# Last stage with channels on partitions, and eight down slabs made ternary there

### What does this kernel compute?

```python
def act_quant(x):        # 8 bits, one scale per token
    scale = 128. / clip(max(abs(x), axis=-1), 1e-5)
    return clip(round(x * scale), -128, 127) / scale
def weight_quant(w):     # ternary, one scale per matrix
    scale = 1. / clip(mean(abs(w)), 1e-5)
    return clip(round(w * scale), -1, 1) / scale
def ffn(x):              # x [.., 2048]; w_gate, w_up [8192, 2048]; w_down [2048, 8192]
    h = silu(act_quant(x) @ weight_quant(w_gate).T) * (act_quant(x) @ weight_quant(w_up).T)
    return act_quant(fwht(h) / sqrt(8192)) @ weight_quant(w_down).T
xn = layernorm(x)
out = x + attention(xn) * silu(ffn(xn))
```

### Which lines change?

In the last stage the second Hadamard factor is computed with the constant matrix as the stationary operand, so that its output has channels on partitions, tokens along the free axis. The maximum per token is taken over the groups on VectorE (`zmx`, one column per token), brought to tokens on partitions by a matmul with the identity, turned into scales, and brought back to all partitions by a matmul of ones with a diagonal matrix; quantization multiplies by that matrix from PSUM. The transposes go; ScalarE writes the quantized bf16 values into a ring of nine groups. The first and the last half group of a block go bank by bank, and each bank's SiLU waits for its own bank. Slabs 48 to 55 of the down matrix are no longer made ternary in the gate/up loop but in the last stage beside its first block, and slabs 56 to 63 are loaded after them in one load of 2 MB by GpSimd's queue. The mean of the absolute down weights is formed one iteration later (`OT` 27). The diff, cut:

```diff
-OT = 26
+OT = 27
+NY = 9
+NLATE = 8
+GLATE = 6
+NTER = 64 - NLATE
...
         def wd_items(oc):
             if oc < OT:
                 return range(ND * oc // OT, ND * (oc + 1) // OT)
-            return range(ND + 64 * (oc - OT - 1) // (62 - OT), ND + 64 * (oc - OT) // (62 - OT)) if OT < oc < 63 else range(0)
+            if OT < oc < 63:
+                return range(ND + NTER * (oc - OT - 1) // (62 - OT), ND + NTER * (oc - OT) // (62 - OT))
+            return range(0)
...
-                if NG - 1 <= m < 2 * NG - 1 - GRES:
+                if NG - 1 <= m < NG - 1 + GLATE - GRES:
...
+            gpsimd.wait_ge(z2_mm, 4)
+            for i in range(NLATE):
+                if i >= 2:
+                    gpsimd.wait_ge(wl_q, i - 1)
+                gpsimd.dma_start(out=wdr[:, i % 2, :], in_=WdT[8 * GLATE + i]).then_inc(ld_wl[i % 2], 16)
+            gpsimd.wait_ge(wl_q, NLATE)
+            gpsimd.dma_start(out=wd8e[:], in_=wd_scr[:, AC - QG:AC, :]).then_inc(ld_wd8[NG - 1], 16)
...
-                    for k in range(4):
-                        q = hb * 4 + k
-                        ps = pzw[hb][:, k * 128:(k + 1) * 128]
-                        mm(ps, z1r[:, m % 3, q, 0, :], sh64[:], True, False)
-                        t = mm(ps, z1r[:, m % 3, q, 1, :], sh64[:], False, True)
-                    t.then_inc(z2_mm, 1)
-
-            def transp(w, g):
...
+                    mm(ps, sh64[:], z1r[:, m % 3, 4 * hb:4 * hb + 4, 0, :], True, False)
+                    mm(ps, sh64[:], z1r[:, m % 3, 4 * hb:4 * hb + 4, 1, :], False, True).then_inc(z2_mm, 1)
+
+            def max_to_tokens(w):
+                tensor.wait_ge(zm_rdy, w + 1)
+                mm(pq[w % 2][:, 0:128], zmx[:], sid32[:], True, True).then_inc(zm_mm, 1)
+
+            def scale_to_rows(w):
+                tensor.wait_ge(zs_rdy, w + 1)
+                mm(pq[w % 2][:, 128:256], ones32[:], zmg[:], True, True).then_inc(zs_mm, 1)
+
+            def down(w, g, half):
+                if half == 0:
+                    tensor.wait_ge(t_ev, w * NG + g + 1)
+                    if w == 0 and GLATE <= g < NG - 1:
+                        tensor.wait_ge(wl_q, 8 * (g - GLATE) + 8)
+                    elif w == 0 and g >= GRES:
+                        tensor.wait_ge(ld_wd8[g], 16)
+                ks = range(4 * half, 4 * half + 4)
+                by_bank = (g, half) in ((0, 0), (NG - 1, 1))
...
+            for w in range(NW):
+                late = 6 if w == 0 else 0
+                if w + 1 < NW and late == 0:
+                    second(w + 1, 0)
+                for s in range(2 * NG):
+                    down(w, s // 2, s % 2)
                     if w + 1 < NW:
-                        transp(w + 1, g)
-                    if w + 2 < NW:
-                        second(w + 2, g)
+                        if 0 <= s + 1 - late < NG:
+                            second(w + 1, s + 1 - late)
+                        if s == (13 if w == 0 and late > 3 else 11 if w == 0 else 8):
+                            max_to_tokens(w + 1)
+                        if s == (14 if w == 0 and late > 3 else 12 if w == 0 else 9):
+                            scale_to_rows(w + 1)
...
             def quant(w, g):
-                m = w * NG + g
-                after(vq.at(vector.tensor_scalar(z2[:, g, :], z2[:, g, :], zsc[:, w % 2:w % 2 + 1], 127.0,
-                                                 ALU.mult, ALU.min)))
-                if m >= 2:
-                    vector.wait_ge(t_tr, m - 1)
-                vector.tensor_scalar(qst[:, g % 2, :], z2[:, g, :], MAGIC, -MAGIC, ALU.add, ALU.add).then_inc(z_q, 1)
...
+                rows = z2[:, g, :].rearrange("p (q t) -> p q t", q=QG)
+                scale = pq[w % 2][:, 128:256].rearrange("p (o t) -> p o t", o=1).broadcast_to([128, QG, 128])
+                after(vq.at(vector.tensor_mul(rows, rows, scale)))
+                vector.tensor_scalar(z2[:, g, :], z2[:, g, :], 127.0, MAGIC, ALU.min, ALU.add).then_inc(z_q, 1)
...
+            def ternary_late(i):
+                vector.wait_ge(wl_sgn, i + 1)
+                vector.scalar_tensor_tensor(wd8[:, 8 * GLATE - NRES + i, :], wdr[:, i % 2, :], thrB[:, 2:3], wsl[:],
+                                            ALU.is_gt, ALU.min, saturate=False).then_inc(wl_q, 1)
...
             def silus(w):
-                scalar.wait_ge(d_mm, w + 1)
                 scalar.wait_ge(z_s2, w + 1)
                 for n in range(4 * w, 4 * w + 4):
-                    if n >= 2:
-                        scalar.wait_ge(d_mul, n - 1)
+                    scalar.wait_ge(d_mm, n + 1)
+                    if n >= 3:
+                        scalar.wait_ge(d_mul, n - 2)
...
+                scalar.activation(y2T[:, m % NY, :, :], z2[:, g, :].rearrange("p (q t) -> p q t", q=QG), AF.Identity,
+                                  bias=nmag[:, 0:1]).then_inc(t_ev, 1)
...
+            def sign_late(i):
+                scalar.wait_ge(ld_wl[i % 2], 16 * (i // 2 + 1))
+                if i:
+                    scalar.wait_ge(wl_q, i)
+                scalar.activation(wsl[:], wdr[:, i % 2, :], AF.Sign, bias=thrB[:, 2:3]).then_inc(wl_sgn, 1)
...
+            for g in range(6):
+                z_evict(0, g)
+            sign_late(0)
+            z_evict(0, 6)
+            z_evict(0, 7)
+            sign_late(1)
             t_evict(0, 0)
             t_evict(0, 1)
...
```

More of the change, by code:

```diff
@@ L90, in sems @@
             return [sem(f"{nm}{i}") for i in range(n)]
-        sid = sbt("sid", [128, 128], BF16)
-        sh128 = sbt("sh128", [128, 128], BF16)
+        sid32 = sbt("sid32", [128, 128], F32)
+        ones32 = sbt("ones32", [128, 128], F32)
+        nmag = sbt("nmag", [128, 1], F32)
         sh64 = sbt("sh64", [128, 128], BF16)
@@ L111, in build_program @@
         md128 = sbt("md128", [128, 1], F32)
-        zmx = sbt("zmx", [128, NG], F32)
         zm1 = sbt("zm1", [128, 1], F32)
@@ L120, in build_program @@
         fx = ExitStack()
-        ones32 = sbt("ones32", [128, 128], F32, fx)
+        sh128 = sbt("sh128", [128, 128], BF16, fx)
         iaT = sbt("iaT", [128, DC, S], BF16, fx)
@@ L127, in build_program @@
         ph = ExitStack()
-        sid32 = sbt("sid32", [128, 128], F32, ph)
+        sid = sbt("sid", [128, 128], BF16, ph)
         khT = sbt("khT", [128, SA], BF16, ph)
@@ L210, in build_program @@
         ph = ExitStack()
-        wd8 = sbt("wd8", [128, AC - NRES, D], F8, ph)
+        wd8 = sbt("wd8", [128, AC - NRES - QG, D], F8, ph)
+        pw = ExitStack()
+        wdr = sbt("wdr", [128, 2, D], F32, pw)
+        pw.close()
+        wd8e = sbt("wd8e", [128, QG, D], F8, ph)
+        pw = ExitStack()
+        wsl = sbt("wsl", [128, D], BF16, pw)
+        pw.close()
+        sil = sbt("sil", [128, 3, 512], F32, ph)
         z1r = sbt("z1r", [128, 3, QG, 2, 128], BF16, ph)
         z2 = sbt("z2", [128, NG, 1024], F32, ph)
-        qst = sbt("qst", [128, 2, 1024], BF16, ph)
-        y2T = sbt("y2T", [128, AC, 128], BF16, ph)
-        sil = sbt("sil", [128, 2, 512], F32, ph)
+        y2T = sbt("y2T", [128, NY, QG, 128], BF16, ph)
+        zmx = sbt("zmx", [128, 128], F32, ph)
+        zmg = sbt("zmg", [128, 128], F32, ph)
         sx = sbt("sx", [128, 2, 2, 512], F32, ph)
@@ L221, in build_program @@
         pzw = [pst(f"pzw{i}", [128, 512], F32, pp) for i in range(2)]
-        pt = [pst(f"pt{i}", [128, 1024], BF16, pp) for i in range(2)]
+        pq = [pst(f"pq{i}", [128, 512], F32, pp) for i in range(2)]
         pp.close()
@@ L252, in build_program @@
         z2_mm, z2_ev, z_q, z_s2 = sem("z2_mm"), sem("z2_ev"), sem("z_q"), sem("z_s2")
-        t_tr, t_ev, d_mm, d_silu, d_mul, o_rdy = (sem("t_tr"), sem("t_ev"), sem("d_mm"), sem("d_silu"),
+        ld_wl, wl_sgn, wl_q = sems("ld_wl", 2), sem("wl_sgn"), sem("wl_q")
+        zm_rdy, zm_mm, zs_rdy, zs_mm = sem("zm_rdy"), sem("zm_mm"), sem("zs_rdy"), sem("zs_mm")
+        t_ev, d_use, d_mm, d_silu, d_mul, o_rdy = (sem("t_ev"), sem("d_use"), sem("d_mm"), sem("d_silu"),
                                                   sem("d_mul"), sem("o_rdy"))
@@ L265, in wd_items, with ternary_slab @@
                 return range(ND * oc // OT, ND * (oc + 1) // OT)
-            return range(ND + 64 * (oc - OT - 1) // (62 - OT), ND + 64 * (oc - OT) // (62 - OT)) if OT < oc < 63 else range(0)
+            if OT < oc < 63:
+                return range(ND + NTER * (oc - OT - 1) // (62 - OT), ND + NTER * (oc - OT) // (62 - OT))
+            return range(0)
+        def ternary_slab(j):
+            return j if j < 8 * GLATE else j + NLATE
         def slabs_a(i):
@@ L368, in ldwd @@
                         sync.wait_ge(wd_q, k - 2 - ND)
-                sync.dma_start(out=wdraw[:, k % 3, :], in_=WdT[KD + k if k < ND else k - ND]).then_inc(ld_wd[k % 3], 16)
+                sync.dma_start(out=wdraw[:, k % 3, :], in_=WdT[KD + k if k < ND else ternary_slab(k - ND)]).then_inc(ld_wd[k % 3], 16)
             def stz1(oc):
@@ L386, in sync_prog @@
```

(218 more changed lines are left out.)

### What does the profiler show before the change?

How to read it: one execution, slowest core, us unless ns; L and a number is a source line. 1 busy time by engine, 2 the same in 40 slices (tenths; PEclk the granted TensorE clock), 3 DMA queues, 4 the chain that set the end, 5 groups by cost and what they waited for, 6 DMA issues and landing times.

```text
span 2405.3 us, 34889 instructions; the slowest of 8 cores (2385.1 to 2405.3 us)
## 1 busy us (share of the span) xinstructions
PE 2097.3 (87%) x12452; PEld 1076.7 (45%) x12452; DVE 1402.1 (58%) x1383; ACT 1345.2 (56%) x1337; POOL 58.0 (2%) x110
## 2 busy tenths in 40 slices
PE   3547879999897999999899999889957899999995
PEld 2334436666543444444344444334434555555442
DVE  6854555666434666666698888787744533443410
ACT  5765449999764666666566666666633322222210
POOL 0000000000000000000000000000000000100110
PEclk8667999999998999999999999999978999999997
DMA  7997968999685899999899999999957333333221
GB/s 230 269 279 275 246 244 257 304 289 304 248 282 189 276 291 294 289 280 286 277 277 292 288 286 300 288 297 299 307 148 271 114 97 107 110 98 109 69 79 36
DMA packets 150441, 558.20 MB, mean 232 GB/s; under 512 B 11520, under 2 KB 77184, under 8 KB 96640
## 3 DMA queue, kind: packets, MB, share of 16 engines
q1 hardware_dynamic: 141152, 511.91, 67.7%
q0 software_dynamic: 9120, 44.05, 8.2%
HBM read 512.93 MB, written 60.82 MB: 239 GB/s over the span
## 4 chain that ended last, share of the span: by engine, by line
PE 54%; DMA 18%; DVE 10%; ACT 9%; issue 7%; SPq 1%; DVEq 0%; ACTq 0%; POOL 0%; POOLq 0%
PE pd L456 18%; PE pu L456 9%; PE pg L456 8%; DMA wdraw<-WdT 8%; PE pwo L456 5%; DMA wraw<-WgT 4%; PE psS L456 4%; ACT attnU L1097 3%; PE pav L456 3%; DMA wraw<-WuT 3%; PE pzw L456 2%; DVE wd8s L908 2%; PE pz L456 1%; PE pt L648 1%; DVE yv L938 1%
## 5 line engine op out<-in xcount | busy, mean ns | idle before, releaser
L456 PE MATMUL pg<-iaT,wt 128*128 128x512 bf16 x2048 | 454.9, 380 | 16.4 <-DVE wt L885 15.9
L456 PE MATMUL pu<-iaT,wt 128*128 128x512 bf16 x2048 | 461.4, 384 | 0.0
L885 DVE SCALAR_TENSOR_TENSOR wt<-wraw,thrB,wsg 128x2048 fp8e4<-128x2048 f32 x128 | 297.2, 2348 | 50.4 <-ACT wsg L1128 46.7
L456 PEld LDWEIGHTS pg<-iaT,wt 128*128 128x128 fp8e4 x2048 | 200.7, 98 | 260.4 <-issue 21.4
L456 PEld LDWEIGHTS pu<-iaT,wt 128*128 128x128 fp8e4 x2048 | 202.9, 99 | 249.0 <-issue 13.4
L456 PE MATMUL pd<-wd,y2T 128*128 128x512 fp8e4 x1280 | 282.1, 379 | 0.0
L1128 ACT ACTIVATE wsg<-wraw,thrB 128x2048 bf16<-128x2048 f32 x128 | 252.5, 1996 | 38.1 <-DMA wraw<-WuT 21.9
L1097 ACT ACTIVATE attnU<-psS,ksc 128x1024 bf16<-128x1024 f32 x256 | 263.3, 1113 | 9.5 <-PE psS L456 7.1
L1187 ACT COPY y2T<-pt 128x1024 bf16<-128x1024 bf16 x64 | 64.0, 1012 | 310.6 <-PE pt L648 310.6
L965 DVE TENSOR_REDUCE zmx<-z 128x1 f32<-128x1024 f32 x64 | 77.8, 1219 | 217.9 <-ACT z L1196 217.9
L456 PEld LDWEIGHTS pd<-wd,y2T 128*128 128x128 bf16 x1280 | 123.8, 98 | 142.7
(11 more groups left out here) (132 smaller groups left out, 2185.7 us busy)
## 6 DMA issues: line engine op xcount, KB each, us to landing
wraw<-WgT SPq DMA_DIRECT2D x126, 1024.0 KB, 13.1
wraw<-WuT SPq DMA_DIRECT2D x126, 1024.0 KB, 13.3
wdraw<-WdT SPq DMA_DIRECT2D x108, 1024.0 KB, 12.8
z_scr<-z1st SPq DMA_DIRECT2D x64, 512.0 KB, 10.2
z1r<-z_scr SPq DMA_DIRECT2D x64, 512.0 KB, 4.0
wraw<-WdT SPq DMA_DIRECT2D x20, 1024.0 KB, 7.8
wd_scr<-wd8s SPq DMA_DIRECT2D x40, 256.0 KB, 6.4
wd<-wd_scr SPq DMA_DIRECT2D x5, 2048.0 KB, 18.5
```

Source lines behind the costliest of these rows:

```text
L456: return tensor.matmul(out, w, x, start=start, stop=stop, skip_group_check=skip)
L885: vector.scalar_tensor_tensor(wt[:, oc % 2, mi, :, :], wraw[:, sl, :], thrB[:, mi:mi + 1], wsg[:, mi, :], ALU.is_gt, ALU.min, saturate=Fal ...
```

### How long did it take before?

| what | value |
|---|---|
| time, median of 3 runs | 2418.09 us (2409.49 to 2463.7) |
| profiled execution, its own time | 2406.81 us |
| its span (slowest core) | 2405.3 us |
| PE / DVE / ACT busy | 2097.3 / 1402.1 / 1345.2 us |
| moved by DMA | 558.20 MB, mean 232 GB/s |

### What was expected?

Transfers were taken to bound the gate/up loop from about 1255 us, PE the last stage once its first block has started. 2418 - 27 (loop) - 47 (last stage: 42 plus about 5) gave about 2344 us, range 2305 to 2380.

### What happened to the run time?

The kernel now needs 2.5% less time.

The changed kernel takes 2351.55 us (median of four executions) where the kernel before took 2413.79 us beside it. The ratio is 0.9752, with a 95% interval of 0.9717 to 0.9787: faster by 2.5%, 62 us between the medians. The profiled execution took 2350.54 us, its span 2349.0 us on core 0; before, the slowest was core 1. In the views PE is TensorE, PEld its weight loads, DVE VectorE, ACT ScalarE, POOL GpSimd; `pd` are the sums of the down matmuls, `pzw` the output of the second Hadamard factor, `pq` the two small matmuls for maxima and scales, `sil` the SiLU.

The account below looks back on a forecast made before the run.

Parts of the forecast that it names:

- The loop: Gate/up loop: eight slabs leave it, 10.5 MB or 36 us at 292 GB/s, counted as 27 us less.
- The transposes: Last stage: the transposes of 64 groups go, 64 x 0.45 = 29 us less.
- two small matmuls: Last stage: two per block, for the maxima and the scales, give back about 3 us.
- The block ends: Last stage: finishing banks one by one lets SiLU run under remaining matmuls, about 2.3 us at seven block ends, 16 us.
- The new VectorE work: Last stage: scaling becomes a two-tensor product, about 1.22 us with a PSUM operand, still fitting under some 62 us of PE.
- The first block: Last stage: about 5 us more gained from its idle time and the earlier first bank; eight slabs ready in 60 to 70 us.
- The forecast of the slower side: First block grows by about 50 us, slabs passing singly at 17.5 us; kernel about 2430 us; chance of slower 0.03.

Follow-up runs that it names:

- the slabs late in the freer order: Changed kernel, eight slabs still late, but block 1's second Hadamard from the first half group on and its quantization before block 0 ends: 2364.0 us, ratio 0.9702.

### Why was the prediction right on the time and wrong on the first block?

**The main cause.** The kernel became faster by 2.5% (2413.79 to 2351.55 us) through the new order of the last stage. With channels on partitions the transposes go, the waits at the block ends are gone too, and a steady block went from 68.4 to 62.6 us, in which TensorE idles no longer. The last stage's changes without the move, with all slabs made ternary in the gate/up loop and the first block in the order of the later ones (the layout alone, from here on), measured 0.975 of the kernel before (0.967 to 0.983); the whole change measured 0.9752. The move of the eight slabs added nothing to that as it was placed: it took 27.5 us out of the loop, and the slabs and the order of work made for them put 26 us back into the last stage (593.0 us against 566.5 us for the layout alone).

The steady blocks are not all that the layout alone wins. Its stretch of down matmuls is 58 us shorter than before (497.6 against 555.6 us), and 24.5 us of that lie in the first block, 67.8 us in place of 92.3. Before, TensorE did the second Hadamard of two blocks there, with waits of 13.1 us for ScalarE to take the results out of PSUM in between; now it prepares one block ahead and idles 1.9 us. The changed kernel got only part of this: 11.5 us in the first block, less 5.6 us lost in the second.

**The loop, forecast 27 us less: right, 27.5.** It was held by transfers (DMA busy all the time, 292 GB/s), and 10.5 MB less, the traffic of eight slabs, is 36 us at that rate; some iterations then ran at TensorE's pace, which from 1180 to 1406 us was busy 225.97 of 226 us. With the slabs made ternary in the loop again it was 22 and 27 us longer in two kernels whose loops are the same program, and 33 us longer on another chip, there against the slabs late in the freer order. So the kind of gain was foreseen, and that it came within half a microsecond of a rough count is luck. That the granted clock is not behind it is seen from its value, 0.98 of full speed before and 0.97 after in the same 100 us.

Where TensorE did not set the pace, the loop ran at the rate of its transfers, 281 to 297 GB/s while the DMA engines' share stood at 0.97 to 1.01. The Trainium skill's "HBM Reference", section "Specifications (TRN2)", gives about 358 GB/s per core with both cores of a pair streaming. No stretch read here reached that (the highest slice of the two pages of the profile is 307 GB/s), and the measured rate decides, for the mix of large weight loads and small stores of this loop.

**The transposes, forecast 29 us: right.** The eight transposes of a group, 0.45 us together, are gone from all 64 groups, and the steady block is nothing but down matmuls, second Hadamard (0.86 us in place of 0.89) and two small matmuls of 0.22 us; these make some 3 us over all blocks, as forecast.

**The block ends, forecast 16 us from finishing the banks one by one: the amount is there, the reason is mostly another.** The wait of some 2.4 us per block is gone, but with that order of matmuls undone a block grew by only 0.7 us, and the kernel took 0.979 of the time before (0.972 to 0.986). The rest is left to the third SiLU buffer, the wait per bank, or both. The trace before points to the buffers: with two of them, the fourth SiLU of a block began only when VectorE had taken its product of the second, and TensorE's run of 29 matmuls at 2053.88 us followed it:

```profile
2052.27 0.69 DVE sx L970
...
2053.05 0.70 ACT sil L1182
```

Buffers and waits were not tried one by one, so which of them it is stays open.

**The new VectorE work, forecast to fit under a block: right for steady blocks.** The product that reads PSUM took 1.216 us, as the nearest row had it (1.224). What the forecast overlooked is the maximum: taken for each of 128 tokens over eight channels it took 1.89 us for the same 1024 values, where one result for all of them took 1.22 us before. VectorE was busy 38.4 of 63 us in a steady block, so this hid there. The Trainium skill's "VectorE: DVE Perf Modes", section "The perf-mode tier table (the rule you actually need)", says that a product of two tensors runs at the lowest rate with a PSUM operand, while a product with a scalar in SBUF may run at twice that. The trace agrees in direction, 1.216 us in place of 0.746, 1.6 times as long.

**The first block: wrong, and this is the step that failed.** With "about 5 us more from the first block's idle time" the last stage was to win 47 us; it won 30. The 17 us between are in the main two things. The down matmuls started 6.9 us later than before; 4 of these the layout alone has too (40.9 us from the loop to the first down matmul against 36.9), so they are the layout's own, and the other 3 came with the slabs. And in place of 5 us less, TensorE idled 5 us more in the first two blocks, 18.4 against 13.1 us.

The forecast took two loads in flight at 12.8 us each, with sign and ternary behind them, 60 to 70 us for eight slabs, ready when TensorE arrives. The loads landed in 8.3 us, yet the eight slabs took 85 us, about 9 us each once under way, because each passes through sign, a single sign buffer and ternary, between quantizations and evictions in program order. Even so they were in time: the last was ternary at 1853.6 us, and TensorE came to them at 1858.0. What cost time was ScalarE's program order: it took block 1's second Hadamard out of PSUM only behind the signs of the slabs, and TensorE waited 7.1 us for that in the first block.

And the forecast did not see the order of work that made room for the slabs. Block 1's second Hadamard comes so late that its scales are known only when block 0's matmuls end. Then eight quantizations of 1.93 us stand one after another; the last SiLUs of block 0 stand behind evictions and residuals that wait for them, and TensorE waits 7.7 us for its banks.

Three runs price the two: with the slabs put back and that order kept, the stretch of down matmuls fell from 520.6 to 512.8 us; with the order freed as well, to 497.6; with the slabs late and the order freed, to 507.4. So the order cost 13 to 15 us and the slabs 8 to 10, with 3 to 4 more ahead of the first down matmul. In the freed order the move pays: 33 us less in the loop for 14 us more in the last stage, measured beside the layout alone on one chip, and 0.970 of the kernel before (0.961 to 0.980) against 0.975, though these intervals overlap.

The forecast of the slower side, slabs passing one at a time at 17.5 us each with the last load of 2 MB behind them, did not come: they passed at about 9 us each, and the last load landed 12.1 us after its issue at 1854.1 us, just as TensorE came to it (1866.3 us).

### What carries over to other kernels?

Work moved from a stretch held by transfers to one with free transfers is paid on the engines that process it and in the order of their programs, so price it there, by what each engine must do between two of its pieces, and not by the loads. When room is made in a pipeline's first block by putting off the next block's preparation, add the whole latency from that preparation to its first use: here eight quantizations, 15 us on the chain of waits, more than the slabs themselves cost. Where a change has two halves, measure each alone: as placed here one half gave the whole gain, and the other was worth some 19 us only in another order of work.

### What did the runs show of the hardware?

- A maximum over 1024 float32 values of each partition took 1.22 us with one result per partition, and 1.89 us when it was read with a step of 128 values and left 128 results of eight each. Which of the two costs the time was not parted.
- In the kernel before, eight transposes back to back took 0.45 us of TensorE's time in the chain, 0.06 us each, while their rows alone show 0.219 us as the mean of one: times of single matmuls overlap.
- After an idle stretch of 5.6 us the first 12 matmuls of block 1 took 5.14 us, 0.43 us each, where 16 take 3.45 us, 0.22 each, in a steady block. The granted clock was 0.52 of full speed in the stretch of the twelve (1880.08 to 1885.20 us), the lower of the clock's two levels, 1.2 GHz, and 1.00 in a steady block.
- The gate/up loop of the same kernel took 1009.4 us on one chip and 1036.7 us on another, while the stretch bound by TensorE took 497.6 and 497.2 us: between these two chips what is held by transfers differed, what is held by TensorE did not.
